# One continuous scan over 32 chunks, with the shared expert on pairs of chunks and the routing on fours

### Which function is being tuned?

```python
zxbcdt = einsum('bld,ed->ble', u, W_in)          # z 512 | x 512, B 128, C 128 | dt 8 heads
xBC = silu(causal_conv(xBC, conv_w, 4 taps) + conv_b)
dt = softplus(dt + dt_bias);  dA = exp(dt * A)
state = dA * state + x (outer) dt * B;  y = C . state + x * D      # step by step
yn = rmsnorm(y * silu(z)) * norm_w;  x = layernorm(u + yn @ W_out.T)
shared = (silu(x @ g.T) * (x @ v.T)) @ shared_down.T               # 704 channels
shared *= sigmoid(x @ sgate.T)
w, ids = top_k(softmax(x @ gate.T), 4)                             # 16 experts
out = layernorm(x + shared + sum of w * expert(x) over ids)
```

### What was edited?

- The steps are one list over all 32 chunks, with 4 more at the end, and waits have constant counts. Only the values carried in `state` still begin anew with a sequence.
- The shared expert has channels on the partitions and takes two chunks (256 tokens) at once: 6 groups of up to 128 channels. No transposes; the down product becomes one of rounded halves, which asks for two more passes over each group's result (`slice_hi` on ScalarE, `hidden_lo` on VectorE). It runs one to four steps after the scan.
- Routing (top 4, weights, ranks, slots) is done for four chunks at once, and their rows are written later.
- The differences of the cumulated decays, ten matmuls for 8 heads, become two; the rows for it are put together by small DMAs at the start of each half of a sequence.
- The first of the four taps of the convolution goes from VectorE to ScalarE.
- The weights of the shared expert are loaded and split behind the first step of the scan.

```diff
-                            for j in range(2):
-                                at_row = q * NH + 4 * j
-                                pe.matmul(PD[j][:], csg[:, 1, k], sel[:, at_row:at_row + 4], start=True, stop=False)
-                                for h in range(4):
-                                    mm = pe.matmul(PD[j][:, at(h)], sel[:, at_row + h], csg[:, 0, k],
-                                                   start=False, stop=h == 3)
-                                mm.then_inc(diff_made, 1)
+                        at_row = slice(QR * q, QR * q + QR)
                         for j in range(2):
+                            pe.matmul(PD[j][:], csg[at_row, b % 2, k], rows[at_row, k, 4 * j:4 * j + 4],
+                                      start=True, stop=True).then_inc(diff_made, 1)
```

```diff
-                    def slice_up(c, s):
-                        wait_pa(pe, b, ("up", c, s), more)
-                        product(bank_of(("up", c, s), more)[:, 0:2 * FI], lambda a, d: x1T[:, c % 2, a, d],
-                                lambda a, d: sup[:, a, s, d]).then_inc(pa_made, 1)
-                    def slice_turn(c, s):
-                        n = (b * CH + c) * NSL + s
-                        pe.wait_ge(h_ready, met(n + 1))
-                        pe.wait_ge(hT_ready, met(n))
-                        for j in range(2):
-                            mm = pe.transpose(PG[0:HF, DM + j * P:DM + (j + 1) * P], hb[:, s % 2, at(j, HF)], ident[:])
-                        mm.then_inc(hT_made, 1)
+                def slice_up(p, f):
+                    key = ("up", p, f)
+                    wait_bank(pe, key)
+                    pe.wait_ge(x1lo_ready, 2 * p + 2)
+                    bank, (gate_cols, up_cols) = bank_of(key), columns(f)
+                    def x(a, d):
+                        return x1T[:, p % 2, a, d, :]
+                    mm = product(bank[:, 0:PAIR], lambda a, d: sup[:, a, d, gate_cols], x)
+                    if up_cols is not None:
+                        mm = product(bank[:, PAIR:2 * PAIR], lambda a, d: sup[:, a, d, up_cols], x)
+                    mm.then_inc(pa_made, 1)
+                def slices_down(p, part):
+                    if part == 0:
+                        until(pe, acc_ready, 2 * p)
+                        pe.matmul(PO[:], zero[:], win[0:1, 0, 0, 0:2 * DM], start=True, stop=False)
+                    last = FG // 2 * (part + 1) - 1
+                    pe.wait_ge(hlo_ready, p * FG + last + 1)
+                    for i in range(2):
+                        out = PO[:, at(i, DM)]
+                        for f in range(FG // 2 * part, last + 1):
+                            mm = pe.matmul(out, hh[:, f, at(i)], sdn[:, 0, f], start=False, stop=False)
+                            if f < FULL:
+                                pe.matmul(out, hh[:, f, at(i)], sdn[:, 1, f], start=False, stop=False)
+                                mm = pe.matmul(out, hl[:, f, at(i)], sdn[:, 0, f], start=False, stop=False)
+                            else:
+                                mm = pe.matmul(out, hh[0:REST, f, at(i)], sdn[0:REST, 1, f], start=False, stop=i == 1)
+                    mm.then_inc(dn_half, 1)
```

```diff
+                def hidden_lo(p, f):
+                    i = p * FG + f
+                    dve.wait_ge(hhi_ready, i + 1)
+                    if f < FULL:
+                        dve.tensor_tensor(hl[:, f], hf[:, i % 2], hh[:, f], ALU.subtract).then_inc(hlo_ready, 1)
...
+                def slice_hi(p, f):
+                    i = p * FG + f
+                    act.wait_ge(h_ready, i + 1)
+                    until(act, dn_half, 2 * (p - 1) + (1 if f < FG // 2 else 2))
+                    n = P if f < FULL else REST
+                    act.copy(hh[0:n, f], hf[0:n, i % 2]).then_inc(hhi_ready, 1)
...
+                def first_tap(B, g):
+                    act.wait_ge(raw_in, B * NG + g + 1)
+                    until(act, y_made, (B - 1) * QB)
+                    act.activation(xc[:, B % 2, g], raw[:, g, 0:BLK], ACT.Identity, bias=cb[:, g:g + 1],
+                                   scale=cw[:, g, 0:1]).then_inc(tap_ready, 1)
```

```diff
+                for n in range(NC):
...
+                    pool.tensor_tensor(heads(xs[:]), heads(xtok[:]), over(din[:, b % 2, at(c, NH)]), ALU.mult).then_inc(xs_ready, 1)
+                    until(pool, yg_ready, n)
+                    pool.tensor_tensor(heads(xD[:]), heads(xtok[:]), over(dsk[:]), ALU.mult).then_inc(xD_ready, 1)
+                    if n >= 6:
+                        scatter(n - 6, (0, 1))
+                    if c:
+                        pool.wait_ge(y1_ready, carried(n))
+                        pool.wait_ge(xD_ready, n + 1)
+                        pool.tensor_tensor(xD[:], y1[:], xD[:], ALU.add).then_inc(y2_ready, 1)
+                    if n >= 6:
+                        scatter(n - 6, (2, 3))
...
+                for m in range(NC - 6, NC):
+                    scatter(m, range(TOPK))
```

More of the change, by code:

```diff
@@ L107, in done, with mark, passed @@
             waits_end(self.eng)
+    def mark(self, ins):
+        self.n += 1
+        ins.then_inc(self.sem, 1)
+        return self.base + self.n
+    def passed(self, count):
+        self.eng.wait_ge(self.sem, count)
 def waits_end(eng):
@@ L151, in build, with until @@
         combine(nc, kept, out)
+def until(eng, sem, count):
+    if count > 0:
+        eng.wait_ge(sem, count)
+def until(eng, sem, count):
+    if count > 0:
+        eng.wait_ge(sem, count)
 def mamba(nc, kept, uT, u, w_in, conv_w, conv_b, dt_bias, a_log, d_skip, norm_w, w_out, gate, up, down):
-    ident, ones, half, place = kept.ident, kept.ones, kept.half, kept.place
+    ident, ones, half = kept.ident, kept.ones, kept.half
     PA, PX, PG, PD, PY, PO = kept.banks[0:2], kept.banks[2], kept.banks[3], kept.banks[4:6], kept.banks[6], kept.banks[7]
+    F = NSL * FI
+    FG = (F + P - 1) // P
+    FULL = F // P
+    REST = F - FULL * P
+    PAIR = 2 * P
+    BLOCKS = NC // QB
+    PAIRS = NC // 2
+    SLOTS = 2 * QB
+    QR = 32
+    DL = NE + TOPK + 1
     with ExitStack() as ctx:
@@ L192, in mamba @@
         ut = sb("ut", [P, 2, DM])
-        raw = sb("raw", [P, 2, NG, HALO + BLK])
+        raw = sb("raw", [P, NG, HALO + BLK])
         xc = sb("xc", [P, 2, NG, BLK])
[L195 to L198, removed]
+        dtw = sb("dtw", [P, 6, CH * NH])
+        dts = sb("dts", [P, 2, CH * NH])
+        dA = sb("dA", [P, CH, QR])
+        dec = sb("dec", [P, 2, 3, CH * NH])
+        din = sb("din", [P, 2, CH * NH])
+        quad = sb("quad", [P, QR])
+        coef = sb("coef", [P, 1])
+        lone = sb("lone", [P, 1])
+        pick_h = sb("pick_h", [P, NH])
+        cst = sb("cst", [P, 2, P], F32R)
         csg = sb("csg", [P, 2, 2, P], F32R)
[L200 to L203, removed]
+        rows_raw = sb("rows_raw", [P, NH, P])
+        rows = sb("rows", [P, 2, NH, P], F32R)
+        xtok = sb("xtok", [P, DI])
+        btok = sb("btok", [P, NS])
         xdt = sb("xdt", [P, DI])
@@ new lines, in mamba @@
+        offs = sb("offs", [P, QB, NE])
+        rs = sb("rs", [P, QB, NE])
+        osl = sb("osl", [P, QB, TOPK, NE])
+        slf = sb("slf", [P, QB, TOPK])
+        sloti = sb("sloti", [P, SLOTS, TOPK], I32)
+        gs = sb("gs", [P, 2, PAIR])
+        hf = sb("hf", [P, 2, PAIR])
+        hh = sb("hh", [P, FG, PAIR], F32R)
+        hl = sb("hl", [P, FULL, PAIR], F32R)
+        win_in = sem("win_in")
+        small_in = sem("small_in")
+        sup_in = sem("sup_in")
+        sdn_in = sem("sdn_in")
@@ L347, in over @@
             return bc(ap, 2, [P, NH, HD])
[L349 to L387, removed]
+        def carried(n):
+            return n - n // CH
+        def fills_of(n):
+            B, q, c = n // QB, n % QB, n % CH
+            first = (n // 2 - 1, 0) if n % 2 == 0 else ((n - 3) // 2, FG // 2)
+            shared = [("up", first[0], first[1] + i) for i in range(FG // 2) if 0 <= first[0] < PAIRS]
+            rest = []
+            if q < 3 and B + 1 < BLOCKS and n < NC:
+                rest += [("raw", B + 1, 2 * q), ("raw", B + 1, 2 * q + 1)]
+            if n < NC and n // CH + 1 < BATCH:
+                rest += [(kind, n // CH + 1) for kind, when in (("dt", 3), ("sums", 5), ("cs", 6)) if c == when]
+            if q == 1 and 0 <= (n - 5) // QB < BLOCKS:
+                rest.append(("rank", (n - 5) // QB))
+            return shared, rest
@@ new lines, in mamba @@
+        STEPS = NC + 4
+        order = [("raw", 0, 0), ("raw", 0, 1), ("raw", 0, 2), ("dt", 0), ("raw", 0, 3), ("raw", 0, 4), ("raw", 0, 5), ("sums", 0), ("cs", 0)]
+        for n in range(STEPS):
+            order += sum(fills_of(n), [])
+        place_of = {key: i for i, key in enumerate(order)}
+        read_by = {"raw": (raw_in, lambda B, g: B * NG + g + 1), "up": (h_ready, lambda p, f: p * FG + f + 1),
+                   "dt": (dt_read, lambda b: b + 1), "sums": (dec_ready, lambda b: b + 1), "cs": (cs_ready, lambda b: b + 1),
```

(226 more changed lines are left out.)

1008 lines of the change are left out of this document (444 added, 564 removed).

### What did one profiled run look like?

The page is one execution under the profiler, slowest core; times in us unless marked ns, Lnnn a source line. Parts: engine busy times, 40 slices in busy tenths (PEclk is TensorE's granted clock), DMA queues, the critical chain, the costliest instruction groups (busy, mean ns, idle before and its releaser), DMA issues. The chain is left out here.

```text
span 1299.5 us, 21966 instructions
## 1 busy us (share of the span) xinstructions
PE 1050.3 (81%) x6432; PEld 927.2 (71%) x6432; DVE 814.5 (63%) x2540; ACT 631.6 (49%) x1554; POOL 574.8 (44%) x510
## 2 busy tenths in 40 slices
PE   0599899749989979999979899802999999999900
PEld 0478788637878868788868788702999999999900
DVE  5767777627777667777667765464555555555546
ACT  2345455334455455455445454433555555555513
POOL 1034454113444323444323445353666666666622
PEclk9799999789999999999989999955999999999955
DMA  5000111080111100111100101166677677777585
GB/s 165 0 18 31 45 50 55 26 282 26 46 47 38 50 30 26 52 41 39 50 29 26 42 34 43 46 203 180 105 118 122 118 118 121 120 117 121 87 286 243
DMA packets 80853, 110.37 MB, mean 85 GB/s; under 512 B 10379, under 2 KB 66187, under 8 KB 80523
## 3 DMA queue, kind: packets, MB, share of 16 engines
q0 software_dynamic: 27040, 36.26, 16.5%
q1 hardware_dynamic: 52547, 68.52, 16.4%
q10 hardware_dynamic: 1152, 4.19, 0.8%
HBM read 53.21 MB, written 55.72 MB: 84 GB/s over the span
## 5 line engine op out<-in xcount | busy, mean ns | idle before, releaser
L1234 POOL DMA_INDIRECT sums<-yo,y_row x144 | 223.3, 1551 | 115.3 <-ACT yo L1324 57.5
L486 POOL DMA_INDIRECT x_rows<-x,sloti x128 | 145.6, 1138 | 92.9 <-DVE sloti L977 57.8
L1249 PE MATMUL bank<-we,xT 128*128 x864 | 181.0, 345 | 1.6 <-ACT xT L1304 1.6
L1249 PEld LDWEIGHTS bank<-we,xT 128*128 128x128 f32 x864 | 138.5, 191 | 15.4 <-issue 2.8
L1401 DVE TENSOR_TENSOR hbe<-gse,bank 128x176 f32<-128x176 f32 x144 | 48.7, 338 | 154.4 <-ACT gse L1315 154.4
L1249 PE MATMUL bank<-we,hTe 88*128 x864 | 138.0, 296 | 0.0
L761 ACT COPY hT<-bank 88x256 f32<-88x256 f32 x128 | 47.2, 369 | 185.3 <-PE bank L569 185.3
L577 PE MATMUL bank<-sdn,hT 88*128 88x256 f32 x512 | 132.8, 386 | 0.0
L480 POOL TENSOR_TENSOR y<-y,xD 128x512 f32<-128x512 f32 x28 | 35.6, 1272 | 184.9 <-DVE sloti L977 160.9
L514 PE MATMUL bank<-sup,x1T 128*128 128x352 f32 x512 | 114.9, 347 | 0.0
L1249 PEld LDWEIGHTS bank<-we,hTe 88*128 88x128 f32 x864 | 112.1, 190 | 0.2
(11 more groups left out here) (211 smaller groups left out, 2513.2 us busy)
## 6 DMA issues: line engine op xcount, KB each, us to landing
xr<-x_rows SPq DMA_DIRECT2D x144, 132.5 KB, 2.5
ys<-sums SPq DMA_DIRECT2D x24, 512.0 KB, 10.9
sums<-padrow SPq DMA_DIRECT2D x2, 4096.0 KB, 16.0
raw_e<-in_up SPq DMA_DIRECT2D x16, 352.0 KB
uTb<-in_uT SPq DMA_DIRECT2D x8, 512.0 KB, 4.0
ut<-in_u SPq DMA_DIRECT2D x32, 128.0 KB, 2.2
sums<-acc SPq DMA_DIRECT2D x32, 128.0 KB, 1.7
out_dram<-res_c ACTq DMA_DIRECT2D x8, 512.0 KB, 3.6
```

The source lines that it names most:

```text
L486: pool.indirect_dma_start(kept.x_rows, bass.IndirectOffsetOnAxis(ap=sloti[:, (c - 1) % 2, j:j + 1].bitcast(U32), axis=0), x1[:, (c - 1) % ...
L1234: pool.indirect_dma_start(kept.sums[t % TABLES], bass.IndirectOffsetOnAxis(ap=y_row[:, r:r + 1].bitcast(U32), axis=0), yo[:, t % YO], None ...
L1249: return pe.matmul(out, x[:, a, j * P:(j + 1) * P], we[0:rows, b, bass.ds(at_col + j * width, width)], **flags)
```

### How fast was the old version?

| | |
|---|---|
| time, median of 3 runs | 1300.83 us (1300.23 to 1303.59) |
| the profiled execution | 1301.27 us, span 1299.5 us |
| TensorE matmul busy (PE) | 1050.3 us, 81% |
| VectorE busy (DVE) | 814.5 us, 63% |
| ScalarE busy (ACT) | 631.6 us, 49% |
| GpSimd busy (POOL) | 574.8 us, 44% |
| granted TensorE clock, mean | 0.92 of full speed |

### What was expected?

TensorE was taken to set the scan's pace: 130 us (three quarters of 174) + 20 for ninth steps + 15 at the start - 20 for the late end = 145 us gained; forecast 1153 us, 8 times in 10 between 1085 and 1220.

### What happened to the run time?

The kernel now needs 1.7% more time.

The changed kernel takes 1322.81 us (1319.72 to 1326.48, four runs) against 1301.51 us in the same series: 1.0166 of the time before, 95% interval 1.0142 to 1.0189. It is slower.

What follows compares the result with a forecast made beforehand.

Steps and rivals of the forecast that it cites:

- TensorE sets the pace, so what it loses is gained: Scan, first 845 us: TensorE busy 164.37 of 191 us per sequence; 174 us of its work goes, 130 us counted.
- the decay matmuls: TensorE in the scan: the 256 narrow matmuls for the decays, 37.1 us by busy time, counted as lost work.
- less a quarter: TensorE's summed savings in the scan: as groups overlap, three quarters of 174 us are taken, 130 us.
- the transposes of the shared expert and the idle time before them: TensorE in the scan: 51.5 us of transposes and 39.4 us idle before them go.
- the down product: Shared expert on TensorE: 132.8 us becomes 544 matmuls at 0.16 us, 87 us, so 46 less.
- The up product: Shared expert on TensorE: 1056 matmuls at 0.16 us, 169 us, against 768 at 0.224, 172 us.
- The ninth step: End of each sequence in the scan: the step with little for TensorE to overlap goes, 20 us gained in all.
- The late routing of the last four chunks: End of the scan: 16 indirect writes instead of 4, and the shared expert's lone last steps, 20 us more.
- The start: Between 40 and 60 us, TensorE waits behind VectorE; splitting the shared weights later is worth 15 us.
- The rival: Scan: round trips VectorE, ScalarE, VectorE per channel group stall in-order queues; step 24 us, not some 22; 1325 us; slower: 0.08.
- VectorE was not the limit: Scan: at a step of about 18.5 us VectorE would be near 85% busy, so part of the gain may stop there.

### Why was the prediction wrong?

The prediction was 1153 us, between 1085 and 1220, by 145 us of gain (taken off 1300.8 us, that gives 1156). The kernel took 1322.81 us, 1.7% more than before.

**The main cause.** The step that failed: "TensorE sets the pace, so what it loses is gained". TensorE did lose work, about 75 us at full clock between 80 and some 840 us (estimated as busy time times granted clock, 656 to 581 us), but the time from the first chunk to the last stayed, 745.3 to 745.7 us: TensorE's idle time rose from 77 to 104.5 us and the half clock that follows the gaps cost 79 us instead of 27. The gap lies ahead of the projection of z, which had no idle time before and has 50.9 us now. z overwrites a bank that ScalarE copies x from and that VectorE then reads for its product with dt. In a common step ScalarE stands 4.34 us for the third channel group of the shared expert and then has 5.3 us of queue up to the end of that copy; VectorE takes 0.69 us more, and TensorE has run out of work 1.94 us before z starts. Two edits of ScalarE's queue alone show it: with the convolution's silus ahead of the group and its rounding behind the copies the kernel took 1284.62 us, 38 us less and faster than before the change; with only the one-column exponential left out, which pulls a 1.28 us table load ahead of the copies, 1292.75 us, 30 us less. Both, with the ranks of the last four chunks brought forward as well, took 1280.58 us: they do not add up, whether because they remove the same wait or because another limit stands behind it.

**The work that went was partly cover.** I counted the decay matmuls as pure gain. Before, they and the transposes of the normed rows filled 1.5 us just ahead of z, while ScalarE and VectorE finished with its bank. The change shortened the one, moved the other, and put the third group's product late in the step, so that ScalarE is let go later; that last part is read from the order of one step and was not tried. Ten useless matmuls in that place raised the clock from 0.857 to 0.884, and the kernel was no slower for them (1318.67 us, intervals overlapping).

**The sizes.** The sum took a group's busy time as what its removal frees, less a quarter. Before that quarter it held 91 us for the transposes of the shared expert and the idle time before them, 37 for the narrow decay matmuls and 46 for the down product, 135 us of it busy time; about 75 us of work went. A row's busy time runs on into its neighbours': from one start to the next the narrow decays took 0.79 us of the step before (319.17 to 319.56 and 319.84 to 320.24 us), an estimated 25 us in 32 steps, not 37. The up product, booked as even (172 to 169 us), has 138.5 us of busy time in 704 of its 1056 matmuls, 0.197 us each where 0.16 was assumed; part of that is the half clock. These sizes explain a part of the miss, not its sign.

**The ninth step.** It went, and 20 us were given to that. Nothing of it shows: from copy to copy a chunk takes 745.7/31 = 24.1 us, and took 24.0 before with the ninth steps in it. What leaving it out is worth by itself no run shows.

**The end of the stage.** The late routing of the last four chunks was put at 20 us more; it was 33.6. Routing by fours starts the last writes 44.8 us after the last chunk's copy instead of 26.5, and sixteen writes, most of them 1.26 us apart, take 21.3 us against 4.9 for four. With the ranks ahead of the shared expert there, the kernel took 1316.35 us, 6.5 us less; the rest of this end was not tried. Since the chunks themselves came out even, it is this end, 33.6 us, less 9.5 us at the start, that makes the kernel slower.

**The start.** 15 us were forecast, 9.5 came (first copy of x at 55.4 instead of 64.9 us): right in kind, though no run moves the split of the weights by itself.

**The rival.** Stalls by the round trip VectorE, ScalarE, VectorE were named as the way to a slower kernel, at 1325 us. The time is almost that, and a step of 24 us is what came, but largely by luck. An in-order queue does stall on the channel groups, yet it is ScalarE's, which waits 4.34 us for TensorE's product and only 0.49 us for VectorE in the step shown. With the first group's low half taken later, VectorE's waits for the rounded half fell from 24.2 to 5.7 us and the kernel took 1326.22 us, no faster. By busy time VectorE was not the limit either (132.79 of 191 us), but in seven of 32 steps its late product holds up z.

**Left open.** With ScalarE's queue reordered, the 32 chunks still take 701 us for about 564 us of full-clock work. Two causes are in view, neither tried. In six steps z waits 3.5 to 4.9 us, as VectorE makes its product of x and dt late, behind the slots of four chunks in the step looked at (z starts 0.1 us after that product in every step). And in the sixth step of three sequences the second projection waits 4.6 to 4.7 us for its bank in the changed kernel, as VectorE reads the third group only behind the convolution.

### What carries over to other kernels?

Before taking work away from the busiest engine, look at what it covers: if the next instruction waits for another engine's queue, the work turns into idle time, and on TensorE into half clock after it. Count from one matmul's start to the next, and check busy time against granted clock. Where the profile names one engine for a wait, look in the program for the others that the same instruction waits for. When work is put off to do it in fours, price the last four, which nothing overlaps.

### What did the hardware show?

Behind a gap of 1.94 us in TensorE's work (busy for 0.49 of 2.40 us) the granted clock was 0.50 for 3.4 us, and then full again. Not every gap was followed by this: around one of 1.13 us at z's start the clock stayed full.

```profile
367.43 1.17 PE L576 MATMUL bank<-win,us 128*128 128x512 f32 x4 [1.13 <-ACT xtok L859]
...
366.40:371.00 4.60, 3.51 (x17) 2.40 (x18) 4.29 (x7) 3.03 (x8) 3.84 (x4) 1.00 0.00 0
```

Between 80 and some 840 us the change cost an estimated 52 us more in low clock, beside 27 us more of idle time.

A change of table took 1.28 us and nothing more: the silus before it end at 317.12 us, the load starts at 317.14 and the exponential at 318.44. In some fifty loads of the changed kernel between 100 and 780 us, at most 0.03 us lie on either side of the load. The Trainium skill, "ScalarE: Activation LUTs", "What ACT_TABLE_LOAD costs", gives about 1283 ns for the load, which this agrees with, and about 1380 ns of drain besides, of which this trace shows nothing.
